# Gathering one of two expert rows earlier, and finishing a block-sorted MLP's outputs in another order

## The edit

Each token's two slots are sorted: `lohi` has the smaller and the larger slot, `glh` their gates. The smaller slot always lies in the blocks of the first seven experts. GpSimd waits until those blocks are stored, gathers the lower rows of seven tiles, then waits for all blocks and gathers the upper rows, with the other nine lower rows in between. As blocks are read before others are written, `expert_rows` is first filled with zeros by ten stores. VectorE adds the lower rows in place to `x1r`, for seven tiles ahead of the loop. The normalized rows of all 22 blocks stay in SBUF, so the waits on their ring are gone; pairs are finished in the iterations that `FINISH` lists. Odd blocks are stored by SyncE (four samples each), even ones by GpSimd; before it was 16 blocks by SyncE and the last six by GpSimd.

```diff
-LEAD = 3
+LEAD = 4
+EARLY = 7
+LOWER_AT = (1, 2, 4, 5, 7, 8, 10, 11, 13)
-RN = 8
+FINISH = {6: (0,), 9: (1,), 11: (2,), 13: (3,), 15: (4,), 16: (5,), 18: (6,), 19: (7,), 21: (8, 9, 10)}
...
 # SyncE
             sp.wait_ge(oh88_ready, 1)
+            for b in range(0, NB1, RING):
+                n = min(RING, NB1 - b)
+                sp.dma_start(edram[b * P:(b + n) * P, :].rearrange("(r p) d -> p r d", p=P), es[:, 0:n, :]).then_inc(rows_zero, 16)
             for j in range(NB2):
                 norm_rows(j)
+            sp.wait_ge(rows_zero, 16 * ((NB1 + RING - 1) // RING))
...
+            def row_done(b):
+                sp.wait_ge(es_stored[b % RING], 16 * (b // RING + 1))
+                sp.sem_inc(rows_done, 1)
...
             def step1(b, r):
                 store(b, r)
+                if b >= 2:
+                    row_done(b - 2)
...
-            for j in range(NB2 - SCATTERED):
+            for j in range(1, NB2, 2):
                 out_of_block(j)
...
 # GpSimd
-            for r in range(RING):
-                pool.wait_ge(es_stored[r], 16 * len(range(r, NB1, RING)))
...
+            lower = pool.value_load(cb6[0:1, 0:1], min_val=1, max_val=NB1)
+            pool.wait_ge(rows_done, lower)
...
+            for i in range(EARLY):
+                gather_y(i, 0)
+            pool.wait_ge(rows_done, NB1)
             for i in range(TILES):
-                gather_y(i)
-                if i >= 7 and i % 2 == 1:
-                    power((i - 7) // 2)
-            for m in range((TILES - 6) // 2, NB2 // 2):
+                if i > RING:
+                    pool.wait_ge(xT2_ps, i - RING)
+                gather_y(i, 1)
+                if i in LOWER_AT:
+                    gather_y(EARLY + LOWER_AT.index(i), 0)
+                if i == 11:
+                    power(0)
+                if i == 13:
+                    power(1)
+            power(2)
+            power(3)
+            rows_out(0)
+            rows_out(2)
...
+            for m in range(6, NB2 // 2 - 1):
                 power(m)
-                if m - 1 >= (NB2 - SCATTERED) // 2:
-                    rows_out(2 * m - 2)
-                    rows_out(2 * m - 1)
-            rows_out(NB2 - 2)
-            rows_out(NB2 - 1)
+                rows_out(2 * m - 4)
+            power(NB2 // 2 - 1)
+            for j in range(NB2 - 6, NB2, 2):
+                rows_out(j)
...
 # TensorE (ScalarE likewise): one tile before the first product, was two
-            busy(LAST_BUSY[0], 6)
-            for i in range(LAG):
-                rows_T2(i)
-                if i == 0:
-                    busy(LAST_BUSY[1], 6)
+            busy(LAST_BUSY, 6)
+            rows_T2(0)
             up2(0, 0)
+            rows_T2(1)
...
 # VectorE: routing
+            dve.tensor_copy(cb6[:], cb[0:1, E - 2:E - 1])
+            dve.tensor_tensor(lohf[:, 0, :], f0, f1, ALU.min)
+            dve.tensor_tensor(lohf[:, 1, :], f0, f1, ALU.max)
...
 # VectorE: last stage
+            def lower_half(i):
+                dve.wait_ge(ylo_ready[i % RING], 16 * (i // RING + 1))
+                dve.scalar_tensor_tensor(x1r[:, i, :], yg[:, i, 0, :], glh[:, 0, i:i + 1], x1r[:, i, :], ALU.mult, ALU.add).then_inc(x_half, 1)
...
-                dve.scalar_tensor_tensor(x2a, yg[:, i, 0, :], gates[:, i, 0:1], x1r[:, i, :], ALU.mult, ALU.add).then_inc(c_x2a, 1)
-                dve.wait_ge(c_x2a, i + 1)
-                dve.scalar_tensor_tensor(x2[:, rc, :], yg[:, i, 1, :], gates[:, i, 1:2], x2a, ALU.mult, ALU.add).then_inc(x2_ready, 1)
+                if i >= EARLY:
+                    lower_half(i)
+                dve.wait_ge(x_half, i + 1)
+                dve.wait_ge(yhi_ready[rc], 16 * (i // RING + 1))
+                dve.scalar_tensor_tensor(x2[:, rc, :], yg[:, i, 1, :], glh[:, 1, i:i + 1], x1r[:, i, :], ALU.mult, ALU.add).then_inc(x2_ready, 1)
...
+            for i in range(EARLY):
+                lower_half(i)
             for i in range(LEAD):
                 combine(i)
-            for j in range(NB2 + 4):
+            for j in range(NB2):
                 if j + LEAD < TILES:
                     combine(j + LEAD)
-                if j < NB2:
-                    measure(j)
-                if j >= 5 and j % 2:
-                    scaled((j - 5) // 2)
-                    rotated((j - 5) // 2)
-                    turned((j - 5) // 2)
+                measure(j)
+                for m in FINISH.get(j, ()):
+                    scaled(m)
+                    rotated(m)
+                    turned(m)
```

More of the change, by code:

```diff
@@ L208, in cond_seq_kernel @@
         sloti = sb("sloti", [P, TILES, 2], I32)
+        lohf, glh = (sb(n, [P, 2, TILES]) for n in ("lohf", "glh"))
+        lohi = sb("lohi", [P, 2, TILES], I32)
+        isl, term = sb("isl", [P, 2, TILES]), sb("term", [P, 2, 2, TILES])
+        cb6 = sb("cb6", [1, 1], I32)
         slpi = sb("slpi", [P, TILES, 2], I32)
@@ L255, in cond_seq_kernel @@
         hgb = sb("hgb", [P, 2, P])
-        x2a = big[:, 4 * NT - D:4 * NT]
         gelu0 = sb("gelu0", [P, 2])[:]
         x2 = sb("x2", [P, RING, D])
-        st2, mv2 = sb("st2", [P, 6]), sb("mv2", [P, RN, 2])
-        ve2, rs2 = (sb(n, [P, RN]) for n in ("ve2", "rs2"))
+        st2, mv2 = sb("st2", [P, 6]), sb("mv2", [P, NB2, 2])
+        ve2, rs2 = (sb(n, [P, NB2]) for n in ("ve2", "rs2"))
         YF = 3 * NT + P
-        yn = big[:, YF:YF + RN * D].rearrange("p (j d) -> p j d", d=D)
-        yb, yc, ysn = (big[:, YF + k * D:YF + (k + 2) * D].rearrange("p (j d) -> p j d", d=D) for k in (RN, RN + 2, RN + 4))
+        yb, yc, ysn = (big[:, YF + k * D:YF + (k + 2) * D].rearrange("p (j d) -> p j d", d=D) for k in (0, 2, 4))
+        yn = w2[:].rearrange("p e c d -> p (e c d)")[:, 0:NB2 * D].rearrange("p (j d) -> p j d", d=D)
         yo = w1[:].rearrange("p e f -> p (e f)")[:, 0:NB2 * D].rearrange("p (j d) -> p j d", d=D)
@@ L293, in cond_seq_kernel @@
         GS_RANK2, GS_MAP2 = 14, 25
-        GS_BUSY, LOGIT_BUSY, STYLE_BUSY, GATHER_BUSY, LAST_BUSY = 2, 11, 1, 12, (24, 12)
+        GS_BUSY, LOGIT_BUSY, STYLE_BUSY, GATHER_BUSY, LAST_BUSY = 2, 11, 1, 12, 28
         GS_XT = (8, 9, 10, 11, 12, 13, 14, 16, 17, 18, 19, 20, 21, 21, 22, 22)
@@ L297, in cond_seq_kernel @@
         GS_RESP = (24, 26, 28, 29)
-        SCATTERED = 6
         RESP_BANK = (1, 2, 6, 7)
@@ L315, in cond_seq_kernel @@
          map_ps, map_ready, a2_ready, rank2_ps, oh88_ready, map2_ps, map2_ready, ang_ready, trig_ready,
-         trig8_ready, trigt_ready, trig_ps, gb_ready, cst2_ready, x2pad_ready, abs_ready, hgb_ready, bexp_ready, bias_ps, bias_ready, row_T_ps, row_T_sb,
+         trig8_ready, trigt_ready, trig_ps, gb_ready, cst2_ready, x2pad_ready, abs_ready, lohi_ready, rows_done, lower_done, rows_zero, hgb_ready, bexp_ready, bias_ps, bias_ready, row_T_ps, row_T_sb,
          up_ps, hidA_sb, hidB_sb, down_ps, es_ready, x2_ready, xT2_ps, xT2_sb, up2_ps, hid2_sb, down2_ps,
-         ve2_ready, rs2_ready, yo_ready, c_x2a, b_stats, b_aggr, n_yg, n_yb, n_rot) = map(sem, """
+         ve2_ready, rs2_ready, yo_ready, x_half, b_stats, b_aggr, n_yg, n_yb, n_rot) = map(sem, """
          ld_uv ld_ids ld_small ld_w2 ld_w1 ld_wo ld_rows consts act_own dve_own pool_own gs_zero gs_gram gram_ready
@@ L323, in cond_seq_kernel @@
          onehots rank_ps places eqb_ready tok_ready tile_ready ohp_pool slp_ready map_in map_ps map_ready a2_ready rank2_ps oh88_ready
-         map2_ps map2_ready ang_ready trig_ready trig8_ready trigt_ready trig_ps gb_ready cst2_ready x2pad_ready abs_ready hgb_ready bexp_ready bias_ps bias_ready
+         map2_ps map2_ready ang_ready trig_ready trig8_ready trigt_ready trig_ps gb_ready cst2_ready x2pad_ready abs_ready lohi_ready rows_done lower_done rows_zero hgb_ready bexp_ready bias_ps bias_ready
          row_T_ps row_T_sb up_ps hidA_sb hidB_sb down_ps es_ready x2_ready xT2_ps
-         xT2_sb up2_ps hid2_sb down2_ps ve2_ready rs2_ready yo_ready c_x2a b_stats b_aggr n_yg n_yb n_rot""".split())
+         xT2_sb up2_ps hid2_sb down2_ps ve2_ready rs2_ready yo_ready x_half b_stats b_aggr n_yg n_yb n_rot""".split())
         hg_ready = [sem(f"hg_ready{i}") for i in range(RING)]
@@ L329, in cond_seq_kernel @@
         x_ready = [sem(f"x_ready{i}") for i in range(RING)]
-        yg_ready = [sem(f"yg_ready{i}") for i in range(RING)]
+        ylo_ready = [sem(f"ylo_ready{i}") for i in range(RING)]
+        yhi_ready = [sem(f"yhi_ready{i}") for i in range(RING)]
         w1_ready = sem("w1_ready")
@@ L422, in _ @@
             first_weights2(NB1 - 1)
+            row_done(NB1 - 2)
+            row_done(NB1 - 1)
             def out_of_block(j):
[L426 to L429, removed]
+                samples = [sp.value_load(samp[0:1, SPT * j + q:SPT * j + q + 1]) for q in range(SPT)]
+                sp.wait_ge(yo_ready, j // 2 + 1)
+                for q, sample in enumerate(samples):
                     sp.dma_start(out[bass.ds(sample, 1), :, :].rearrange("s t d -> (s t) d"),
```

(84 more changed lines are left out.)

## The program it belongs to

```python
# stage 2 (token experts): 8 experts, the two best of each token
gates, idx = jax.lax.top_k(softmax(h_flat @ router_w), 2)
gates = gates / gates.sum(-1, keepdims=True)
hid  = relu(einsum('nd,edf->nef', h_flat, exp_w1) + exp_b1)      # FF = 512
eout = einsum('nef,efd->ned', hid, exp_w2) + exp_b2
x    = x + einsum('ned,ne->nd', eout, combine)                   # combine: the gates
# stage 3 (one expert per sample)
h = gelu(einsum('bsh,bhi->bsi', x, Wi[e]) + bi[e])
r = einsum('bsi,bih->bsh', h, Wo[e]) + bo[e] + x
y = (r - mean(r)) * rsqrt(var(r) + 1e-12) * gamma[e] + beta[e]
# stage 4: each pair of columns is rotated by the sample's theta or phi
```

## Baseline

| | before |
|---|---|
| time, median of 3 | 308.05 us (307.82 to 308.45) |
| profiled execution, its time / span | 303.59 us / 301.9 us |
| mean granted TensorE clock | 0.817 of full speed |
| TensorE products, busy | 223.2 us (74%) |
| VectorE, busy | 166.8 us (55%) |
| GpSimd, busy | 132.6 us (44%) |
| ScalarE, busy | 125.9 us (42%) |
| gathers of `expert_rows` (32) | 31.0 us of GpSimd |

### Profiler output for the unedited kernel

One profiled execution on the slowest core, in us unless ns is written; L12 is line 12 of the kernel. 1 busy time (PEld: TensorE's weight loads), 2 busy tenths in 40 slices (PEclk: granted clock), 3 DMA queues, 4 the chain that ended last, 5 costly groups with the idle time before them and its releaser, 6 DMA issues.

```text
span 301.9 us, 6539 instructions
## 1 busy us (share of the span) xinstructions
PE 223.2 (74%) x1522; PEld 188.4 (62%) x1522; DVE 166.8 (55%) x671; ACT 125.9 (42%) x386; POOL 132.6 (44%) x210
## 2 busy tenths in 40 slices
PE   3765499878983548899999999974578676899300
PEld 1144374378872535799999999733577565799200
DVE  4964675587459961455555555311045666577920
ACT  2323353535323141566666666300265344476100
POOL 4677743004342357455555551077546751011270
PEclk9965555567985559999999999999579899799755
DMA  1211299733344101247655454431233433241010
GB/s 19 38 42 52 62 308 352 199 72 89 79 86 141 39 12 43 68 104 108 115 103 107 109 107 85 126 113 53 80 117 109 124 105 101 86 126 50 19 46 0
DMA packets 34025, 28.63 MB, mean 95 GB/s; under 512 B 7123, under 2 KB 26621, under 8 KB 33989
## 3 DMA queue, kind: packets, MB, share of 16 engines
q1 hardware_dynamic: 28420, 17.53, 23.6%
q0 software_dynamic: 2976, 5.97, 7.9%
q10 hardware_dynamic: 2592, 4.72, 5.3%
HBM read 23.54 MB, written 5.05 MB: 95 GB/s over the span
## 4 chain that ended last, share of the span: by engine, by line
PE 55%; DVE 14%; POOL 12%; issue 11%; DMA 4%; ACT 2%; POOLq 0%; ACTq 0%; SPq 0%; DVEq 0%
PE bank L1013 19%; PE bank L1033 12%; PE bank L1080 7%; POOL big L488 4%; PE bank L905 3%; POOL ohp L569 2%; PE bank L946 2%; POOL big L601 2%; PE bank L1009 1%; PE bank L1077 1%; PE bank L949 1%; PE bank L823 1%; POOL out_dram L608 1%; DVE big L1461 1%; PE bank L867 1%
## 5 line engine op out<-in xcount | busy, mean ns | idle before, releaser
L588 POOL DMA_INDIRECT hg<-h_rows,map x39 | 37.1, 950 | 36.2 <-PE bank L1009 28.7
L1033 PE MATMUL bank<-w,hid 128*128 x312 | 41.6, 276 | 1.1 <-issue 0.8
L1013 PE MATMUL bank<-hgT,ws 128*128 128x128 f32 x312 | 41.3, 275 | 0.0
L601 POOL DMA_INDIRECT big<-expert_rows,sloti x32 | 31.0, 967 | 22.6 <-DMA expert_rows<-es 13.6
L1033 PEld LDWEIGHTS bank<-w,hid 128*128 128x128 f32 x312 | 38.0, 192 | 1.8 <-issue 1.7
L1013 PEld LDWEIGHTS bank<-hgT,ws 128*128 128x128 f32 x312 | 37.9, 192 | 0.3 <-DVE hgT L1389 0.3
L743 ACT ACTIVATE hid<-bank,bh 128x128 f32<-128x128 f32 x78 | 24.4, 364 | 31.7 <-PE bank L1013 15.7
L792 ACT ACTIVATE hid<-bank,bh 128x128 f32<-128x128 f32 x88 | 25.2, 370 | 26.8 <-PE bank L1013 17.6
L1397 DVE TENSOR_SCALAR hid<-bank,bh 128x128 f32<-128x128 f32 x78 | 23.7, 345 | 22.4 <-PE bank L1013 14.2
L1080 PE MATMUL bank<-wo,hid 128*128 x176 | 26.5, 299 | 7.7 <-issue 5.7
L1013 PE MATMUL bank<-big,ws 128*128 x176 | 28.1, 309 | 4.0 <-issue 1.9
(11 more groups left out here) (331 smaller groups left out, 389.8 us busy)
## 6 DMA issues: line engine op xcount, KB each, us to landing
ws<-in_L_cond_Wi_dram ACTq DMA_DIRECT2D x18, 256.0 KB
b2blk<-in_L_cond_exp_b_dram SPq DMA_DIRECT2D x39, 64.0 KB
expert_rows<-es SPq DMA_DIRECT2D x39, 64.0 KB
w<-in_L_cond_exp_w_dram SPq DMA_DIRECT2D x1, 2048.0 KB, 15.7
gb<-in_L_cond_gamma_dram SPq DMA_DIRECT2D x22, 64.0 KB, 2.6
gb<-in_L_cond_beta_dram SPq DMA_DIRECT2D x22, 64.0 KB, 2.9
h_rows<-big SPq DMA_DIRECT2D x4, 256.0 KB, 2.4
ws<-in_L_cond_Wi_dram SPq DMA_DIRECT2D x4, 256.0 KB
```

What stands on the lines that cost most here:

```text
L588: pool.indirect_dma_start(out=hg[:, b % RING, :], out_offset=None, in_=hdram, in_offset=bass.IndirectOffsetOnAxis(ap=map1[:, b:b + 1], axi ...
L601: pool.indirect_dma_start(out=yg[:, i, k, :], out_offset=None, in_=edram, in_offset=bass.IndirectOffsetOnAxis(ap=sloti[:, i, k:k + 1], axi ...
L1013: last = mm(ps[2 + 2 * (c // 2) + u][:, c % 2 * P:(c % 2 + 1) * P], ws[:, w, c * P:(c + 1) * P], rows, start=True, stop=True)
L1033: last = mm(ps[6 + u][:, 0:D], hid[:, u, c, :], w2[:, bass.ds(e, 1), c, :], start=(c == 0), stop=(c == FC - 1))
```

## Timing with the edit

New time over old: 0.9422, so faster.

| | before | after |
|---|---|---|
| time, median of 10 runs each | 307.31 us (304.26 to 308.45) | 294.66 us (288.19 to 297.73) |
| ratio, 95% interval | | 0.9422 (0.9367 to 0.9477) |
| profiled execution, its time / span | 303.59 / 301.9 us | 295.28 / 293.4 us |

The kernel became faster.

The account below looks back on a forecast made before the run. The prediction took VectorE's scaling and combining, not TensorE, to bound the last stage. From 308.05 us it took off 12 (pace), 2.5 (entry) and 2 (tail) to reach 291.5 us, range 286 to 297.

Parts of the forecast that it names:

- The pace, 12 us of a possible 14.1 us: Last stage: blocks go from 3.02 towards 2.19 us each over 17 blocks; at most 14.1 us to gain, 12 taken.
- VectorE sets the pace between them: Last stage: scaling a pair and combining the next tile take VectorE 2.60 us, and TensorE's next transpose waits for that tile.
- Three pairs finished instead of four, while tiles are combined: Last stage: fewer pairs finished on VectorE during combining, as part of taking its wait apart; no separate size given.
- The entry, 2.5 us earlier: Last stage's start: lower rows already there and one tile instead of two before the first product save 2.5 us.
- early gathers as a danger: Seven early gathers after the last store, ahead of upper rows, with pace still 3.02 us: about 313 us; slower 0.03.
- ScalarE's idle 7.95 us before its first Gelu: Last stage's start: wait until 212.72 us without a named releaser, expected to move along, not to go.
- The tail, 2 us: After the last product: the power no longer queues behind outputs and two engines share the outputs, saving 2 us.
- Zero stores and small operations in slack: Added zero stores and small VectorE operations were to fall where their engines had slack; no cost in the sum.

## Looking back

### Why the prediction was right, and where it was not

The main cause of the gain is the pace of the first twelve blocks of the last stage: from the first normalization to the twelfth the kernel took 39.1 us and takes 28.8 us. Three parts of the change make it together. Tiles are combined four blocks ahead instead of three, so that finishing a pair no longer stands between a tile and TensorE. GpSimd's powers (the inverse root of a pair's variances), which wait for VectorE, are moved behind most row gathers, so that the gathers no longer wait behind them. And the gathers wait for TensorE's transposes, so that fewer of them follow each other every 1.25 us. On the kernel before, the distance of four alone left the twelve blocks at 38.5 us. With the powers moved as well they took 29.6 us, but 24 gathers then ran on end, the stage began 11.1 us later, counted from the last expert rows, and the kernel took 304.8 us. With the gathers' wait added, at most 14 ran on end, the twelve blocks took 32.0 us and the kernel 296.2 us, against 306.6 us for the kernel before on the same chip (ratio 0.9635, 0.9584 to 0.9687). The whole change with only the distance put back to three took 303.6 us, 35.5 us of it for the twelve blocks. The clock of TensorE does not explain the pace: its mean granted share in that stretch was 0.89 before and 0.94 after, and its products there became 3.0 us shorter, of 10.3 us.

- **The time and its direction**: 291.5 us was predicted, with 286 to 297 us, and 294.66 us was measured. Not every term of the sum came: from trace to trace the 21 steps of the last stage gave 12.0 us (12 predicted), the tail 3.4 us (2 predicted), and the first normalization came 7.0 us later (2.5 us earlier was predicted). That the time still lies in the range is owed to the pace, to a tail sized too small, and to the width of the range.
- **The pace, 12 us of a possible 14.1 us**: the size was right. From the first to the last normalization 62.6 us became 50.6 us, 12.0 us less, 10.3 us of them in the first 11 of the 21 steps. The reason was half of it. The prediction read from the chain that VectorE sets the pace, and that taking its wait apart frees the rest. But distance four alone, on the kernel before, left the 11 steps at 38.5 us: GpSimd's gathers then stood behind its powers, which wait for VectorE (9.06 us of idle before the first), and results of TensorE came late. The step that failed is "VectorE sets the pace between them": the chain names the wait that ends last, and a second limit, almost as slow, stood behind it. With the powers moved behind the gathers as well, the 11 steps took 29.6 us.
- **Three pairs finished instead of four, while tiles are combined**: no effect seen, at a distance of three. With the pairs put back besides the distance the kernel took 303.8 us, with the distance alone put back 303.6 us.
- **The entry, 2.5 us earlier**: this step failed. The first tiles were to come sooner with their lower rows already there and one tile instead of two ahead of the first product. But the first normalization came at 226.22 us instead of 219.23 us; 3.6 us of that lie ahead of the experts' first gather, and kernels without the early gathers also start the experts 2.2 to 3.5 us later than that trace. From the last expert rows on, the entry did become shorter (25.5 to 21.9 us), but the seven early gathers made the token experts' last results late: 87.7 us instead of 80.7 us. Without early gathers that stretch is 80.7 us again and the kernel takes 294.85 us, about as long as the change; with the early gathers 2.2 us apart it is 81.0 us and the kernel takes 290.6 us (310.5 us for the kernel before on that chip). The prediction named early gathers as a danger only if they queued ahead of the upper rows; they ended at 200.87 us, and the upper rows waited until 207.64 us for the stores.
- **ScalarE's idle 7.95 us before its first Gelu, expected to move along**: it did, and it is more than one wait. The change has 7.22 us at the end of the experts and 4.64 and 5.12 us in the entry, all for results of TensorE while gathers run closely. The 7.95 us of the kernel before were such a wait too. Its first product of the last stage is recorded until 205.61 us, and ScalarE starts on it at 212.72 us, while 16 gathers run from 196.47 to 216.19 us:

```profile
204.46 1.15 PE L1013 MATMUL bank<-big,ws 128*128 x8 [0.28 <-issue]
212.72 0.37 ACT L792 ACTIVATE hid<-bank,bh 128x128 f32<-128x128 f32 x1 [7.95 <-remote]
```

- **The tail, 2 us**: the reason was right, the size too small. From the last normalization to the end of the span 20.1 us became 16.6 us. GpSimd's last output ends 8.3 us after the last normalization begins (276.81 to 285.11 us), where it was 12.2 us (281.80 to 293.96 us). All kernels with the new outputs have 16.6 us, all without them 20.1 us. Which of the two parts gives more, the earlier power or the second engine, was not tried.
- **Zero stores and small operations in slack**: nothing speaks against it. The first gather for the experts came at 116.6 us instead of 113.0 us, but kernels without these additions have it at 115.2 to 116.5 us.

What remains open is what in the chip holds TensorE's results back. Not run either was the kernel with the distance of four and the gathers' wait but with the powers left between the gathers.

### What to carry to other kernels

When the chain of waits names an engine, look for the wait that would be next, and cost both before adding up: on the kernel before, the distance alone gave 2.0%, the powers' move on top of it left 0.6%, and the gathers' wait with both 3.7%. Gathers that a later stage needs are not free because GpSimd is idle: tie them to the consumer's progress, or space them, and look at whether the other engines' results still arrive on time. An engine that waits for a product with no named releaser, long after the product's recorded end, deserves a look at what was being gathered then.

### What the runs showed of the hardware

Row gathers of 128 rows issued 1.25 us apart made TensorE's results reach the other engines late: by some 6 us at the end of the experts, and by 14.3 us when 24 gathers ran on end. Gathers 1.9 us apart (the experts' own) and 2.2 us apart left the experts at 80.7 to 81.0 us, but for one trace of 83.0 us, whose granted clock was 0.86 in their first 14.3 us. At the end of the experts TensorE's records show nothing of the delay: the last two products ahead of it start 0.89 us apart as the ones before, the granted clock is 0.99 and the DMA engines are 0.51 busy. It shows only in the start times of the engines that wait.

In all ten traces the last stage's first normalization starts after a run of 13 to 24 gathers 1.25 us apart has ended, 2.4 to 5.6 us after the end of its last gather. In the kernel before a run of 16 ends at 216.19 us and the normalization starts at 219.23 us; with 24 on end it is 229.66 and 233.89 us.
